# Residuals and biases of the norms summed by TensorE in the accumulation groups

### What is the reference?

```python
# layer 0: attention over tokens with a value matrix for each code, feed-forward
scores = q @ k.T / sqrt(16);  attn = softmax(scores)
out = sum over r in 0..3 of (attn * (adj == r)) @ (src @ Wv[r] + bv[r])
x = LN(src + out @ Wo + bo) * g1 + beta1                 # sum 0
x = LN(x + gelu(x @ W1 + b1) @ W2 + b2) * g2 + beta2     # sum 1
# layer 1: two graph attention hops, feed-forward
h = gat(gat(x, W1g, a1), W2g, a2)
h = LN(x + h) * g_ln1 + b_ln1                            # sum 2
y = LN(h + relu(h @ w_ff1 + b_ff1) @ w_ff2 + b_ff2) * g_ln2 + b_ln2   # sum 3
```

### What does the change do?

The residual goes into the bank on TensorE. Ahead of each sum's product, `go_around` turns the residual, which is in SBUF with features on partitions, to token order with two transposes into the sum's bank, the first of which starts the accumulation group; the product is then added with `start=False`. The biases of sums 0, 1 and 3 come as three bfloat16 parts that add up to the float32 value: VectorE splits them once near the start, and one bfloat16 matmul of ones (3 partitions) against the parts (256 columns) adds them for a sum. VectorE's statistics and norms read the bank, and `resid`, `summed_in` and `x_tok` are gone with GpSimd's and VectorE's residual work. The input in token order (512 KB) is not loaded, the broadcast rows shrink from 11 to 2 (704 to 128 KB), and a load of the biases comes in fourth place. The program orders of TensorE, VectorE and ScalarE are new in many places; ScalarE's has one more pair of table loads (`exp_table`, `gelu_table` around `inverse_denominators(3)` and `second_input(0)`), and `keep_busy` at the start has 11 matmuls for 9.

```diff
@@ -56,7 +58,7 @@
 INPUTS = [("x_t", (D, B * N), F32), ("adj_t", (128, B, NC, N), I32), ("w_early", (D, 2 * D), F32),
           ("cols", (D, NCOLS), F32), ("bv", (R, D), F32), ("w_v", (D, R * D), F32), ("w_late", (D, W_END), F32),
-          ("w_g", (D, 2, D), F32), ("x_tok", (128, B, NC, D), F32), ("rows", (NROWS, D), F32)]
+          ("w_g", (D, 2, D), F32), ("rows", (NROWS, D), F32), ("biases", (3, 3 * D), F32)]
 
...
-        x_t, x_tok = sb("x_t", [128, B, N]), sb("x_tok", [128, B, NC, D])
+        x_t = sb("x_t", [128, B, N])
+
+        bias_rest, bias_parts = sb("bias_rest", [3, 3, D]), sb("bias_parts", [3, 3, D], BF16)
+        bias_rows = sb("bias_rows", [3, 3, NC, D], BF16)
         adj_in = sb("adj_in", [128, B, NC, N], I32)
         hidden_bias = sb("hidden_bias", [128, B, NC, N], BF16)
...
-        result = [x_tok[:, b] for b in range(B)]
-        resid, summed_in = L("resid", [128, NC, D]), L("summed_in", [128, NC, D])
+        result = L("result", [128, NC, D])
...
+                sp.dma_start(bias_rest[:].rearrange("p n d -> p (n d)"), a["biases"]).then_inc(biases_in, 16)
...
-                sp.dma_start(x_tok[:], a["x_tok"]).then_inc(tok_in, 16)
...
-
-                def join_rows():
-
-                    pool.wait_ge(rows_in, 16)
-                    nc.gpsimd.tensor_tensor(rows[:, 4, :], rows[:, 4, :], rows[:, ROW_B2, :], ALU.add)
-                    nc.gpsimd.tensor_tensor(rows[:, 8, :], rows[:, 8, :], rows[:, ROW_BFF2, :],
-                                            ALU.add).then_inc(row_sums, 1)
-                    pool.wait_ge(row_sums, 1)
-
-                def over_tokens(k):
-                    return rows[:, k:k + 1, :].broadcast_to([128, NC, D])
-
-                def residual(b, n):
-                    if n == 0:
-                        if b == 0:
-                            pool.wait_ge(tok_in, 16)
-                        nc.gpsimd.tensor_tensor(resid[b][:], x_tok[:, b], over_tokens(ROW_BO),
-                                                ALU.add).then_inc(resid_ready[0], 1)
-                        return
-                    pool.wait_ge(normed[n - 1], b + 1)
-                    nc.gpsimd.tensor_tensor(resid[b][:], unit[b], over_tokens(ROW_G[n]),
-                                            ALU.mult).then_inc(resid_step, 1)
-                    pool.wait_ge(resid_step, RESID_ORDER.index((b, n)) + 1)
-                    nc.gpsimd.tensor_tensor(resid[b][:], resid[b][:], over_tokens(ROW_G[n] + 1),
-                                            ALU.add).then_inc(resid_ready[n], 1)
-
-                RESID_ORDER = ((0, 1), (0, 2), (1, 1), (2, 1), (3, 1), (1, 2), (2, 2), (3, 2), (0, 3), (1, 3),
-                               (2, 3), (3, 3))
 
                 nc.gpsimd.memset(ident[:], 0.0).then_inc(const_ready, 1)
...
-                value_weights(); split_max(0); spread_a(); hide(); join_rows(); residual(0, 0); residual(1, 0)
-                residual(2, 0); residual(3, 0); split_max(1); split_max(2); residual(0, 1); split_max(3)
-                residual(0, 2); residual(1, 1); residual(2, 1); residual(3, 1); residual(1, 2); residual(2, 2)
-                residual(3, 2); residual(0, 3); residual(1, 3); residual(2, 3); residual(3, 3)
+                value_weights(); split_max(0); spread_a(); hide(); split_max(1); split_max(2); split_max(3)
...
-                inverse_std(2, 0); exps(0, 0); keep_turned(2, 0); inverse_denominators(3); gelu_table()
-                hidden_act(1, 0, 0); second_input(0); hidden_act(1, 0, 1); hidden_act(2, 0, 0); hidden_act(2, 0, 1)
-                exp_table(); inverse_std(3, 0); inverse_std(1, 1); edges_in(0, 1); keep_turned(3, 0)
-                keep_turned(1, 1); inverse_std(2, 1); gelu_table(); hidden_act(3, 0, 0); edges_in(1, 0)
-                hidden_act(3, 0, 1); keep_turned(2, 1); exp_table(); exps(0, 1); exps(1, 0); inverse_std(3, 1)
...
+                inverse_std(2, 0); gelu_table(); hidden_act(1, 0, 0); keep_turned(2, 0); exp_table()
+                inverse_denominators(3); second_input(0); gelu_table(); hidden_act(1, 0, 1); hidden_act(2, 0, 0)
+                hidden_act(2, 0, 1); exp_table(); inverse_std(3, 0); inverse_std(1, 1); edges_in(0, 1)
+                keep_turned(3, 0); keep_turned(1, 1); inverse_std(2, 1); gelu_table(); hidden_act(3, 0, 0)
+                edges_in(1, 0); hidden_act(3, 0, 1); exp_table(); exps(0, 1); keep_turned(2, 1); inverse_std(3, 1)
...
                     pe.wait_ge(more_ready, NC * B)
 
+                def go_around(b, n):
+
+                    at = (x_t[:, b, :], ff_in[b], hop_first[b], ff_in[b])[n]
+                    for c in range(NC):
+                        nc.tensor.matmul(SUM_BANK[n][b][:, 128 * c:128 * c + 128], at[:, 128 * c:128 * c + 128],
+                                         ident[:], is_transpose=True, start=(c == 0), stop=False,
+                                         skip_group_check=True)
+                    if n in BIAS:
+                        nc.tensor.matmul(SUM_BANK[n][b][:, 0:N], ones_bf[0:3, :], bias_rows[:, BIAS[n]].rearrange(
+                            "p c d -> p (c d)"), start=False, stop=False, skip_group_check=True)
+
                 def attention_sum(b):
                     if b == 0:
                         pe.wait_ge(late_in[0], 16)
                         pe.wait_ge(prep_kept, 1)
+                        pe.wait_ge(bias_split, 1)
                     else:
                         pe.wait_ge(*emptied((0, 29, 30, 31)[b]))
+                    go_around(b, 0)
                     pe.wait_ge(mix_ready, b + 1)
-                    for c in range(NC):
-                        for n in range(2):
+                    for n in range(2):
+                        for c in range(NC):
                             last = nc.tensor.matmul(X_BANK[b][:, 128 * c:128 * c + 128],
-                                                    mixed[:, n, 128 * c:128 * c + 128], wo[:, n, :], start=(n == 0),
-                                                    stop=(n == 1))
+                                                    mixed[:, n, 128 * c:128 * c + 128], wo[:, n, :], start=False,
+                                                    stop=(n == 1), skip_group_check=True)
                     last.then_inc(sum_mm[0], 1)
...
                     pe.wait_ge(hid_act[f][b], FC if b == 0 else 2 * half + 2)
+                    if half == 0:
+                        go_around(b, 1 + 2 * f)
                     for c in range(2 * half, 2 * half + 2):
                         for t in range(NC):
                             last = nc.tensor.matmul(X_BANK[b][:, 128 * t:128 * t + 128],
                                                     hid[b][:, c, 128 * t:128 * t + 128], (w2, wf2)[f][:, c, :],
-                                                    start=(c == 0 and t == 0), stop=(c == FC - 1),
+                                                    start=False, stop=(c == FC - 1),
...
                     else:
-                        for t in range(NC):
-                            for c in range(NC):
+                        go_around(b, 2)
+                        for c in range(NC):
+                            for t in range(NC):
                                 last = nc.tensor.matmul(Y_BANK[b][:, 128 * t:128 * t + 128],
                                                         att[b][:, c, 128 * t:128 * t + 128], wh[b][:, c, :],
-                                                        start=(c == 0), stop=(c == NC - 1))
+                                                        start=False, stop=(c == NC - 1), skip_group_check=True)
                     last.then_inc((back_mm[0], sum_mm[2])[h], 1)
 
...
-                keep_busy(9)
...
+                keep_busy(11)
...
 
+                def token_sum(b, n, c):
+                    return SUM_BANK[n][b][:, 128 * c:128 * c + 128]
+
                 def statistics(b, n):
 
                     dve.wait_ge(sum_mm[n], b + 1)
-                    dve.wait_ge(resid_ready[n], b + 1)
-                    nc.vector.tensor_tensor(summed_in[b][:], SUM_BANK[n][b][:, 0:N].rearrange("p (c d) -> p c d", c=NC),
-                                            resid[b][:], ALU.add).then_inc(added[n], 1)
-                    dve.wait_ge(added[n], b + 1)
-                    for c in range(NC):
-                        last = nc.vector.bn_stats(stat[b][:, c, :], summed_in[b][:, c, :])
+                    for c in range(NC):
+                        last = nc.vector.bn_stats(stat[b][:, c, :], token_sum(b, n, c))
                     last.then_inc(stat_done[n], 1)
...
                     for c in range(NC):
-                        last = nc.vector.tensor_scalar(unit[b][:, c, :], summed_in[b][:, c, :], mean_var[b][:, c, 0:1],
...
-                        last = nc.vector.scalar_tensor_tensor(out=unit[b][:, c, :], in0=summed_in[b][:, c, :],
```

(113 more changed lines are left out.)

28 lines of the change are left out of this document (9 added, 19 removed).

### What did one profiled run look like?

The page is one execution under the profiler, slowest core; times in us unless marked ns, Lnnn a source line. Parts: engine busy times, 40 slices in busy tenths (PEclk is TensorE's granted clock), DMA queues, the critical chain, the costliest instruction groups (busy, mean ns, idle before and its releaser), DMA issues.

```text
span 126.5 us, 2460 instructions; the slowest of 8 cores (125.0 to 126.5 us)
## 1 busy us (share of the span) xinstructions
PE 105.4 (83%) x900; PEld 74.4 (59%) x900; DVE 101.1 (80%) x260; ACT 80.8 (64%) x179; POOL 41.1 (32%) x54
## 2 busy tenths in 40 slices
PE   6959889994979999899799999865977999899700
PEld 6925565552544647346455897744765697888600
DVE  0308997999978995999999657987899899998570
ACT  4045965500567669982855999899679976775410
POOL 6000599995012201045023301740436007224000
PEclk9999999999999999999999999999999999999995
DMA  4999996000000000000000000000000000010111
GB/s 76 125 279 289 306 262 224 2 0 0 5 0 0 8 0 0 0 8 0 0 5 0 3 0 0 0 5 0 3 0 0 0 0 3 5 41 0 47 44 49
DMA packets 2592, 5.66 MB, mean 45 GB/s; under 512 B 400, under 2 KB 1680, under 8 KB 2448
## 3 DMA queue, kind: packets, MB, share of 16 engines
q1 hardware_dynamic: 2576, 5.45, 15.9%
HBM read 4.93 MB, written 0.52 MB: 43 GB/s over the span
## 4 chain that ended last, share of the span: by engine, by line
DVE 34%; PE 33%; ACT 23%; issue 7%; DVEq 0%; ACTq 0%
PE pair L439 6%; DVE probs_one L675 5%; PE bank L483 5%; ACT hid L342 5%; PE pair L464 4%; DVE hid L792 4%; DVE row_max L657 4%; DVE hid L797 4%; PE bank L391 3%; ACT v_base L355 3%; DVE heads_qk L757 3%; DVE stat L746 3%; ACT probs L302 2%; PE pair L558 2%; ACT L335 2%
## 5 line engine op out<-in xcount | busy, mean ns | idle before, releaser
L250 POOL TENSOR_TENSOR resid<-heads_qk,rows 128x256 f32<-128x256 f32 x12 | 12.1, 1008 | 51.3 <-DVE heads_qk L757 51.3
L657 DVE TENSOR_REDUCE row_max<-pair 128x4 f32<-128x1024 f32 x16 | 19.0, 1218 | 4.3 <-PE pair L439 4.2
L675 DVE SCALAR_TENSOR_TENSOR probs_one<-adj_in,probs 128x1024 f32<-128x1024 int32 x16 | 21.3, 1354 | 0.9 <-ACT probs L302 0.8
L302 ACT ACTIVATE probs<-pair 128x1024 f32<-128x1024 f32 x16 | 15.8, 1019 | 5.1 <-PE pair L469 5.0
L558 PE MATMUL pair<-w_late,hid 128*128 128x128 f32 x96 | 12.9, 280 | 1.1 <-ACT hid L342 0.9
L439 PE MATMUL pair<-heads_qk 32*128 32x256 f32 x128 | 9.2, 399 | 4.8 <-DVE row_max L657 2.8
L558 PEld LDWEIGHTS pair<-w_late,hid 128*128 128x128 f32 x96 | 11.7, 192 | 2.3 <-ACT hid L342 2.2
L547 PE MATMUL pair<-heads_qk,w_late 128*128 128x256 f32 x48 | 11.9, 385 | 0.0
L342 ACT ACTIVATE hid<-pair,cols 128x256 f32<-128x256 f32 x24 | 9.8, 477 | 2.1 <-PE pair L547 2.0
L439 PEld LDWEIGHTS pair<-heads_qk 32*128 32x128 f32 x128 | 6.1, 184 | 8.2 <-issue 4.5
L483 PE MATMUL bank<-probs,v_base 128*32 128x256 f32 x128 | 10.2, 387 | 0.6 <-DVE mixed L735 0.6
(11 more groups left out here) (118 smaller groups left out, 208.6 us busy)
## 6 DMA issues: line engine op xcount, KB each, us to landing
adj_in<-in_adj_t SPq DMA_DIRECT2D x1, 1024.0 KB, 9.3
w_late<-in_w_late SPq DMA_DIRECT2D x1, 768.0 KB, 14.2
rows<-in_rows SPq DMA_DIRECT2D x1, 704.0 KB, 12.9
w_late<-in_w_late SPq DMA_DIRECT2D x1, 512.0 KB, 10.6
x_tok<-in_x_tok SPq DMA_DIRECT2D x1, 512.0 KB, 11.4
out_t<-x_tok SPq DMA_DIRECT2D x4, 128.0 KB, 2.1
x_t<-in_x_t SPq DMA_DIRECT2D x1, 384.0 KB, 5.6
wv<-in_w_v SPq DMA_DIRECT2D x1, 256.0 KB, 9.5
```

The lines of the kernel that those rows point to most:

```text
L250: nc.gpsimd.tensor_tensor(resid[b][:], unit[b], over_tokens(ROW_G[n]), ALU.mult).then_inc(resid_step, 1)
L302: nc.scalar.activation(probs[:, b % 2, q, :], pair[at % 3][:].rearrange("p g i -> p (g i)"), ACT.Exp).then_inc(exp_done, 1)
L657: nc.vector.tensor_reduce(row_max[:, b % 2, c, 2 * half:2 * half + 2, :].rearrange("p g j -> p (g j)"), pair[at % 3][:].rearrange("p g (j ...
L675: nc.vector.scalar_tensor_tensor(out=heads(probs_one[:, q, :]), in0=code, scalar=1.0, in1=src, op0=ALU.is_equal, op1=ALU.mult).then_inc(ma ...
```

### How long did it take before?

| | before |
|---|---|
| device time, median of 3 runs | 128.13 us (128.04 to 128.25) |
| profiled execution | 128.42 us |
| its span, first to last instruction, slowest core | 126.5 us (8 cores: 125.0 to 126.5) |
| TensorE matmul, busy | 105.4 us, 83%, 900 instructions |
| VectorE (DVE), busy | 101.1 us, 80% |
| ScalarE (ACT), busy | 80.8 us, 64% |
| GpSimd (POOL), busy | 41.1 us, 32% |
| GpSimd, residual groups of lines 250 and 253 | 12.1 + 9.9 = 22.0 us |
| chain that ended last, by engine | DVE 34%, PE 33%, ACT 23%, issue 7% |
| mean of one mask (line 675, 16 of them) | 1.354 us |
| mean of one scaling in the last norm (line 767, 8 of them) | 0.481 us |
| mean of one maximum (line 657), and DVE's longest wait for scores there | 1.218 us, 3.3 us |
| granted TensorE clock, mean of the 8 cores | 0.981 to 0.988 of full speed |

### What was expected?

No engine alone was taken to bound the kernel: TensorE nearly full from 30 to 75 us, ScalarE to 90, VectorE to 105. 128.1 - 6.0 given back + 2.5 lost = 124.6 us, range 121.5 to 127.9.

### Faster or slower?

The edit saved 0.87% of the run time.

| | before | changed |
|---|---|---|
| device time, median | 128.18 us (20 runs) | 127.0 us (20 runs) |
| ratio to before, 95% interval | | 0.9913 (0.9892 to 0.9935) |
| span of the profiled execution, slowest core | 126.5 us | 125.2 us |
| TensorE matmul, busy | 105.4 us, 83% | 110.7 us, 88% |
| VectorE, busy | 101.1 us, 80% | 91.8 us, 73% |

The kernel is faster by 0.9%, 1.1 us. The forecast was 3.5 us. (Some executions of either kernel are disturbed and take 128.5 to 142 us; the ratio leaves those out.)

A forecast was written before the change was run, and what follows sets the result against it.

The forecast's parts named there:

- TensorE's new work: Residual transposes and bias matmuls: 0.33 us a sum, 4.8 us in all; some four sums where TensorE is full, 1.0 us lost.
- VectorE's additions: 16 residual additions of 0.42 us removed; seven on the chain from 89 to 108 us, 2.9 us, and 0.4 in the tail.
- GpSimd's work slowing VectorE: VectorE freed from GpSimd's residual work beside it: 1.0 us in the front, 1.0 in the VectorE-bound stage, 0.7 in the tail.
- The extra pair of table loads: ScalarE's new order adds 2 x 1.28 us in its full stage; part hides in its waits, 1.5 us lost.
- The splitting of the biases inside VectorE's wait for the first scores: VectorE's splitting, an estimated 2 us, falls into its 3.3 us wait for the first scores.
- The way to a slower kernel: TensorE paces 30-75 us, ScalarE 75-90: eight sums' 2.6 us and table pair's 2.6 paid, 4.0 saved; 129.3 us; slower 0.12.

### Why the forecast had the direction right and the gain three times too large

The main cause of the small gain: the change swaps one cost for another of the same size. GpSimd's residual work had cost the kernel 4.4 us: with that work alone left out it took 123.56 us, against 128.0 us with it. TensorE's transposes and bias matmuls cost 4.7 us in the old program orders: 128.40 us with them, 123.71 us without. What is left is the gain of the new orders, 1.4 us (127.0 against 128.40 us), of which one place on ScalarE is 1.3 us.

The forecast was a sum: 6.0 us given back by VectorE and GpSimd, 1.0 us lost on TensorE, 1.5 us lost to ScalarE's extra pair of table loads, so 124.6 us. Measured in the same order: 4.1 us given back by both together, 4.7 us lost on TensorE, 1.4 us gained by the new orders with the extra pair among them; that makes 0.8 us, near the 1.1 us measured directly. The step that failed most is TensorE's 1.0 us. Term by term:

- **TensorE's new work, 1.0 us: the step that failed most, by 3.7 us.** It measured 4.7 us in the old orders. In the new ones it measured 2.8 us (127.0 against 124.24 us with the matmuls left out), but without them the clock of TensorE fell on some cores, which hid about 1.4 us. Two errors make up the miss. The first is the price of a sum: 0.33 us forecast with a bias, 0.43 to 0.58 us on the chain, as the bias matmul of 256 columns took 0.21 us where half of two transposes' 0.22 us was set down. The second, the larger, is where it counts: four sums were taken to lie where TensorE is full, and 14 of 16 stand on the changed kernel's chain. From 30 to 75 us TensorE had been busy for 13.6 to 14.4 of every 15 us; once VectorE gets faster, the pace passes to it, and its share of the chain went from 33 to 63%.
- **VectorE's additions, 3.3 us of the 6.0: the step that failed on the side of the gains.** Seven additions on the chain from 89 to 108 us and one in the tail were counted in full. The old chain has three in that stretch and seven in all, 2.5 us, so the count was a misreading. And even that was not to be had: taken away on top of GpSimd's work, the additions brought nothing that can be measured (0.9680 of before, against 0.9654 with them kept), although four of them, 1.6 us, were still on the chain once GpSimd was silent. VectorE had 34% of the old kernel's chain, and 16% of it then, with TensorE at 43%; so TensorE and ScalarE are likely to have been next in line, but that is not shown place by place. One price was left out too: the norm's first step reads the bank in 404 ns, where it took 339 ns from SBUF without GpSimd beside it.
- **GpSimd's work slowing VectorE, 2.7 us of the 6.0: right in its mechanism, too small.** It measured 4.4 us. It was sized from two places of the trace, and the one in the front, 1.0 us, was close: the two masks went from 3.47 to 2.34 us. The whole of VectorE's groups would have said more: the same instructions take 7.7 us less without GpSimd, among them the masks (1354 to 1228 ns each), the edges' slope (556 to 415 ns) and the last norm's scaling (481 to 345 ns). The 22.0 us set down for GpSimd's residual work were too few as well: 28.6 us went, 5.6 us of them in the four first residuals beside the masks.
- **The extra pair of table loads, 1.5 us lost: wrong in sign and in place.** Without it the kernel took 128.31 us, 1.3 us more. The pair lets half of a hidden layer be activated before the denominators, and so spares TensorE a wait of 1.39 us. It was taken to fall into ScalarE's full stretch from 75 to 90 us (14.12 of 15 us busy); it runs between 66.6 and 70.7 us, where ScalarE without it stood idle for 2.31 us.
- **The splitting of the biases inside VectorE's wait for the first scores: right.** It takes 3.0 us where 2 were estimated and ends at 9.12 us, and in the old orders the first maximum starts at 9.75 us with it and at 9.74 us without.
- **The way to a slower kernel was the nearer reading of TensorE.** It had TensorE hold the pace and eight sums paid in full, 2.6 us, where 4.7 were measured; it had 4.0 us given back, where 4.1 were, but not only behind 90 us: with GpSimd silent the same matmuls already start at 28.99 instead of 30.41 us. It did not come to its 129.3 us because the table loads, which it charged with 2.6 us, gained 1.3 us.

The delay of the first scores by 1.2 us, which the trace after the change shows, was not forecast and is not the cause either: with the first scores put back ahead the kernel took 126.64 us, 0.9898 of before against 0.9913, which the intervals do not tell apart.

The Trainium skill, SBUF — State Buffer, section "Who interferes with whom", says that a VectorE instruction with two SBUF inputs contends with a GpSimd instruction that reads SBUF, that one with at most one SBUF input outside the 2-port modes does not, and that `tensor_scalar` can enter such a mode. The traces agree in each of these points: the masks and the edges, with two inputs from SBUF, were slowed (edges' slope 412 to 944 ns with GpSimd working, 392 to 426 ns without), a `tensor_scalar` from SBUF to SBUF too (376 to 284 ns), while the additions that read a bank and one SBUF tile (418 and 421 ns) and the statistics with their one input (286 and 285 ns) were not.

What stays open: the 4.4 us are those of GpSimd's residual work as a whole. No wait of VectorE, TensorE or ScalarE for GpSimd shows in the old trace, and the slow instructions are those that overlap GpSimd's, so the slowing is the likely way; but no run had GpSimd busy without touching SBUF to set the two apart. A part of the 4.4 us can be chance of the inputs' arrival: in the two profiled executions, 4.7 us apart in span, the first mask starts at 22.05 us with GpSimd's work and at 21.55 us without, ahead of the first residual at 24.07 us. How the 4.7 us of TensorE divide into transposes and bias matmuls was not tried.

### What carries over to other kernels?

Before work is moved onto the engine that is already 90% busy in most stretches, leave out the old work without putting in the new (here 123.7 us), and leave it out one engine at a time: that shows which of the savings is real (GpSimd's) and what the replacement may cost at most (4.1 us here, and it cost 4.7). The work of an engine far from its limit can be dear through the neighbour that it slows: compare the fastest and the mean time of the same instruction in the trace. And two savings read off the same chain need not add up: here the second brought nothing once the first was made. Last, look at the granted clock of every core before the effect of a leave-out run is taken for the cost of the work: here a clock that fell only without the work hid a third of it.

### What did the runs show of the hardware?

- GpSimd's residual work, 28.6 us of elementwise instructions in SBUF (41.1 against 12.5 us busy), made VectorE's instructions 7.7 us longer in all. Single ones doubled (the edges' slope, 944 ns where its fastest took 412 ns), and GpSimd's own multiplications, most of them 730 ns, went up to 1650 ns.
- Reading a norm's input from the bank instead of SBUF made `tensor_scalar` of 128x128 longer, 404 ns against 339 ns without GpSimd's disturbance; the statistics took the same from either (289 and 285 ns), and so did the last norm's scaling (347 and 345 ns).
- A bfloat16 bias matmul with only 3 rows and 256 columns took 0.21 us between two float32 ones, as long as two float32 transposes of 128x128 (0.22 us).
- With the residual matmuls left out, the granted clock of TensorE fell to 0.50 (the 1.2 GHz level) for some 2 us on two of eight cores, after a wait of 1.70 us, and cost 1.4 us there; the six others, with the same program and the same wait, kept 1.00.
